# Transposed tokens by way of device memory in a fused norm, attention and expert kernel

**Profile.** The page is one execution under the profiler, slowest core; times in us unless marked ns, Lnnn a source line. Parts: engine busy times, 40 slices in busy tenths (PEclk is TensorE's granted clock), DMA queues, the critical chain, the costliest instruction groups (busy, mean ns, idle before and its releaser), DMA issues.

```text
span 792.0 us, 20048 instructions
## 1 busy us (share of the span) xinstructions
PE 736.3 (93%) x6588; PEld 679.2 (86%) x6588; DVE 585.5 (74%) x1025; ACT 500.9 (63%) x881; POOL 278.0 (35%) x223
## 2 busy tenths in 40 slices
PE   2948899999999888999999999999999999999957
PEld 1426678888887688999999999999999999999957
DVE  5766577777777676778778778778788778788545
ACT  3832234334333566877877877877877877877780
POOL 0012333333333004353453453453443443443420
PEclk9987999999999988999999999999999999999989
DMA  8995333333334385788888888788888888886249
GB/s 288 354 351 154 115 101 105 99 103 100 110 106 135 112 319 174 180 246 236 211 249 229 216 252 227 214 255 218 223 251 210 235 251 213 230 249 177 35 105 333
DMA packets 89047, 157.85 MB, mean 199 GB/s; under 512 B 26496, under 2 KB 66560, under 8 KB 78976
## 3 DMA queue, kind: packets, MB, share of 16 engines
q1 hardware_dynamic: 74720, 138.87, 54.2%
q0 software_dynamic: 14304, 18.69, 14.6%
HBM read 111.67 MB, written 37.37 MB: 188 GB/s over the span
## 4 chain that ended last, share of the span: by engine, by line
PE 86%; DVE 5%; issue 3%; DMA 2%; ACT 1%; another core or an unknown queue 1%; POOL 0%; SPq 0%; POOLq 0%; DVEq 0%; ACTq 0%
PE ps L825 28%; PE ps L623 26%; PE ps L679 6%; PE ps L730 5%; PE ps L753 3%; PE ps L692 3%; PE ps L703 2%; PE ps L877 2%; PE ps L717 2%; PE ps L741 2%; PE ps L641 2%; PE ps L764 1%; PE ps L711 1%; DMA xn<-x 1%; PE ps L670 1%
## 5 line engine op out<-in xcount | busy, mean ns | idle before, releaser
L825 PE MATMUL ps<-arena_r 128*128 128x256 f32 x1872 | 235.2, 286 | 4.8 <-DVE arena_r L1114 3.9
L825 PEld LDWEIGHTS ps<-arena_r 128*128 128x128 f32 x1872 | 231.5, 195 | 5.3 <-issue 5.3
L623 PE MATMUL ps<-arena_r 128*128 128x256 f32 x1872 | 233.8, 284 | 0.0
L623 PEld LDWEIGHTS ps<-arena_r 128*128 128x128 f32 x1872 | 226.8, 192 | 0.0
L426 POOL TENSOR_TENSOR fence_out<-eps_col 128x1 f32<-128x1 f32 x39 | 78.7, 2017 | 284.3 <-DVE arena_f L1127 284.3
L480 ACT ACTIVATE arena_r<-arena_f 128x2048 fp32r<-128x2048 f32 x78 | 145.4, 1920 | 4.6 <-DMA arena_f<-w 4.6
L428 POOL DMA_INDIRECT sum_rows<-arena_f,pair_slot x78 | 123.6, 1585 | 18.1 <-issue 17.0
L562 ACT ACTIVATE arena_f<-ps,arena_f 128x256 f32<-128x256 f32 x156 | 65.5, 472 | 91.9 <-PE ps L825 71.1
L1143 DVE TENSOR_TENSOR arena_r<-arena_f,arena_r 128x2048 fp32r<-128x2048 f32 x39 | 89.4, 2293 | 34.7 <-ACT arena_r L480 34.7
L1053 DVE TENSOR_TENSOR arena_f<-ps,cst 128x512 f32<-128x512 f32 x128 | 84.7, 684 | 23.0 <-PE ps L730 18.7
L1155 DVE TENSOR_TENSOR arena_r<-arena_f,arena_r 128x512 fp32r<-128x512 f32 x78 | 56.0, 718 | 55.8 <-ACT arena_r L570 54.6
(11 more groups left out here) (132 smaller groups left out, 852.8 us busy)
## 6 DMA issues: line engine op xcount, KB each, us to landing
arena_f<-w SPq DMA_DIRECT2D x78, 1024.0 KB
xs_rows<-spare_rows SPq DMA_DIRECT2D x39, 258.0 KB, 4.6
arena_f<-xs_rows SPq DMA_DIRECT2D x39, 258.0 KB, 3.8
pair_chunk<-xn SPq DMA_DIRECT2D x32, 256.0 KB, 2.5
arena_f<-b SPq DMA_DIRECT2D x39, 128.0 KB, 4.4
xn<-x SPq DMA_DIRECT2D x8, 512.0 KB, 8.6
x_chunk<-xn SPq DMA_DIRECT2D x32, 128.0 KB
arena_f<-sum_rows SPq DMA_DIRECT2D x8, 512.0 KB, 7.6
```

The source lines that it names most:

```text
L623: last = pe.matmul(out_ap, lhs(a), rhs(b), start=start and n == 0, stop=stop and n == 2, **kw)
L825: last = pe.matmul(ps[:, 2 + hp, o * SLOT:(o + 1) * SLOT], w1_r[par][:, a, at:at + P], xs_r[:, b, k * SLOT:(k + 1) * SLOT], start=(m == 0 ...
```

**Timings so far.**

| what | before |
|---|---|
| median of 3 | 794.28 us (791.51 to 796.57) |
| the profiled execution | 793.88 us, its span 792.0 us |
| TensorE busy | 736.3 us (93%) |
| VectorE / ScalarE / GpSimd busy | 585.5 / 500.9 / 278.0 us |
| 0 to 60 us: TensorE busy, DMA | 33.77 us, 331 GB/s |
| 60 to 100 us: TensorE busy | 17.36 + 17.57 us |
| 100 to 270 us: TensorE, VectorE, ScalarE busy | 167.54, 127.74, 66.42 us |
| TensorE waits before L730 for the rows of the routing (L1019) | 9.1 us, once |
| token transposes L670, matmuls | 64, median 273 ns each |
| token transposes' share of the chain, 100 to 262 us | 3.5% |
| DMA issues, KB each | x 8 x 512, constants 642, weights of the projections 256 + 512 + 256, spare rows 39 x 258, token loads 32 x 128 |

**Reference program.**

```python
xn = _layernorm(x)
# retention attention: 16 heads of 16, one decay per head, causal
q, k, v = xn @ W_q.T, xn @ W_k.T, xn @ W_v.T            # split into heads
decay[h, i, j] = gammas[h] ** (i - j) if i >= j else 0
attn = einsum('bihd,bjhd->bhij', q, k) * decay / sqrt(16)
y = einsum('bhij,bjhd->bihd', attn, v)
yn = (y - mean) / sqrt(var + EPS)                        # per sequence and head
att = (yn * gn_weight + gn_bias) @ W_o.T
# experts: top 2 of 8, softmax weights
probs = softmax(xn @ gate_w.T + gate_b)
h = relu(xn @ w1[e] + b1[e]); y_e = h @ w2[e] + b2[e]
ffn = sum over the token's top 2 of probs[e] * y_e
return x + att + ffn
```

**Modification.** The head stores each group's transposed tokens to a new tensor in device memory, `xt_rows`, in two stores a group. The copies of a group wait for the stores of the group two before. The chunks load from `xt_rows`, and the token transposes in the chunks are gone; the high and the low part are made from the loaded chunk. The spare rows are stored in fives behind each group's stores instead of in one loop, and the first chunks' loads wait for the stores of the first groups. Later loads wait for the low part (`xt_l`) instead of the transposes (`xt_psum`).

```diff
+    xt_rows = nc.dram_tensor("xt_rows", [NT, P, KC * P], F32).ap()
...
             def tokens_stage(n, par):
-                sp.dma_start(x_chunk[par][:], xn[:, bass.ds(n, 1), :].rearrange("p a d -> p (a d)")).then_inc(s[f"xc{par}"], 16)
+                sp.dma_start(x_chunk[par][:], xt_rows[bass.ds(n, 1)].rearrange("a p d -> (a p) d")).then_inc(s[f"xc{par}"], 16)
...
-            sp.wait_ge(s["ln_xn"], 1)
-            tokens_stage(0, 0)
-            tokens_stage(1, 1)
-            sp.wait_ge(s["spare"], 1)
-            with sp.Fori(0, NS) as sl:
+            def transposed_out(g, par):
+                sp.wait_ge(s["ln_t_sb"], KC * (g + 1))
+                for k in range(KC):
+                    sp.dma_start(xt_rows[g * GRP:(g + 1) * GRP, :, k * P:(k + 1) * P].rearrange("t p i -> p t i"),
+                                 x_grp_t[:, par, k].rearrange("p (t i) -> p t i", t=GRP)).then_inc(s[f"xt_out{par}"], 16)
+
+            def spare_out(sl):
                 sp.dma_start(xs_slots[bass.ds(sl, 1)].rearrange("a p d -> (a p) d"),
                              spare_rows[:].rearrange("p j d -> p (j d)")).then_inc(s["spare_rows_out"], 16)
+
+            sp.wait_ge(s["spare"], 1)
+            for g in range(NG):
+                transposed_out(g, g % 2)
+                for sl in range(g * 5, min(g * 5 + 5, NS)):
+                    spare_out(sl)
+                if g == 1:
+                    sp.wait_ge(s["xt_out0"], 16 * KC)
+                    tokens_stage(0, 0)
+                    tokens_stage(1, 1)
...
-            sp.wait_ge(s["ln_xn"], NG)
-            sp.wait_ge(s["xt_psum"], 1)
+            for par in range(2):
+                sp.wait_ge(s[f"xt_out{par}"], 16 * KC * NG // 2)
+            sp.wait_ge(s["xt_l"], 1)
             tokens_stage(2, 0)
...
-                    wait(sp, s["xt_psum"], i + 2)
+                    wait(sp, s["xt_l"], i + 2)
                     tokens_stage(i + 3, 1 - par)
...
             def ln_copies(g, par):
                 wait(act, s["ln_logit_psum"], g - 1)
+                wait(act, s[f"xt_out{par}"], 16 * KC * (g // 2))
...
             def tokens_high(n, par):
-                act.wait_ge(s["xt_psum"], n + 1)
+                act.wait_ge(s[f"xc{par}"], (n - par) * 8 + 16)
...
-                nc.scalar.activation(xt[:, par, 0], ps[:, 4, 0:D], ACT.Copy).then_inc(s["xt_h"], 1)
+                nc.scalar.activation(xt[:, par, 0], x_chunk[par][:], ACT.Copy).then_inc(s["xt_h"], 1)
...
-            def x_transposes(n, par):
-                pe.wait_ge(s[f"xc{par}"], (n - par) * 8 + 16)
-                wait(pe, s["v"], n)
-                for k in range(KC):
-                    last = pe.transpose(ps[:, 4, k * P:(k + 1) * P], x_chunk[par][:, k * P:(k + 1) * P], ident)
-                last.then_inc(s["xt_psum"], 1)
-
             def key_value_projection(n, par):
+                wait(pe, s["v"], n)
                 pe.wait_ge(s["xt_h"], n + 1)
                 pe.wait_ge(s["xt_l"], n + 1)
...
-                V.tensor_tensor(xt[:, par, 1], ps[:, 4, 0:256], xt[:, par, 0].bitcast(F32), ALU.subtract).then_inc(s["xt_l"], 1)
+                V.tensor_tensor(xt[:, par, 1], x_chunk[par][:], xt[:, par, 0].bitcast(F32), ALU.subtract).then_inc(s["xt_l"], 1)
...
+            for par in range(2):
+                dve.wait_ge(s[f"xt_out{par}"], 16 * KC * NG // 2)
             V.memset(state_f, 0.0).then_inc(s["st_f"], 1)
```

More of the change, by code:

```diff
@@ L262, in build @@
             "route dve_route route_exp route_mask route_psum rows_done route_done tables_done "
-            "xc0 xc1 rc0 rc1 xt_psum xt_h xt_l kv_psum q_psum k_f q_f v kt_psum qt_psum k_t q_t q_diag "
+            "xc0 xc1 rc0 rc1 xt_out0 xt_out1 xt_h xt_l kv_psum q_psum k_f q_f v kt_psum qt_psum k_t q_t q_diag "
             "s_psum s_f y_psum across_done u_psum st_t st_f y_t y_stats "
@@ L662, in _, with key_value_projection @@
                 ln_step(g, g % 2)
-            def x_transposes(n, par):
-                pe.wait_ge(s[f"xc{par}"], (n - par) * 8 + 16)
+            def key_value_projection(n, par):
                 wait(pe, s["v"], n)
-                for k in range(KC):
-                    last = pe.transpose(ps[:, 4, k * P:(k + 1) * P], x_chunk[par][:, k * P:(k + 1) * P], ident)
-                last.then_inc(s["xt_psum"], 1)
-            def key_value_projection(n, par):
                 pe.wait_ge(s["xt_h"], n + 1)
@@ L774, in chunk @@
                     across(i, par)
-                if within(i + 2, NT):
-                    x_transposes(i + 2, par)
                 if within(i + 1, NT):
@@ L792, in _ @@
             pe.wait_ge(s["ln_logit"], NG)
-            x_transposes(0, 0)
             pe.wait_ge(s["w_split_h"], 3)
@@ L804, in _ @@
             key_transposes(0, 0)
-            x_transposes(1, 1)
             query_transposes(0, 0)
```

**Outcome.** The edit cost 2.1% of the run time.

| what | before | after |
|---|---|---|
| median | 793.35 us (10 runs) | 809.23 us (9 runs) |
| ratio after / before, 95% interval | | 1.0208 (1.0186 to 1.0230) |
| the profiled execution's span | 792.0 us | 809.5 us |
| start of the last group's copies in the head | 39.6 us | 49.3 us |
| rows of the routing made (start of the first cast) | 61.4 us | 70.2 us |

The kernel is 2.1% slower. Of the 17.5 us between the spans of the two profiled executions (the medians are 15.9 us apart), 8.8 lie in the head, 7.5 in the stretch of the chunks, 1.2 behind it. TensorE's granted clock was 1.00, its 2.4 GHz level, from 100 to 250 us in both traces, so the clock has no part in what the chunks lost there.

A forecast was written before the change was run, and what follows sets the result against it. The prediction took the head's full DMA queue (355 GB/s) to delay the routing, and VectorE's queries to set the chunks' pace. Sum: 794.3 + 8.7 (head) - 1 (chunks) = about 802 us, range 793 to 811.

The forecast's parts named there:

- the sign: Whole kernel: slower by over 1% given chance 0.47, within 1% 0.44, faster by over 1% 0.09.
- the head: Head: group 7's copies wait for store 5, queued behind spare rows in full DMA engines; 8.7 us late, passed on whole.
- the chunks: All 32 chunks: removing the token transposes gains 1 us, as TensorE then stands idle until the same query transposes.
- The removed transposes were off the path: Chunks: query transposes wait for VectorE's queries anyhow, so the token transposes' own 32 x 0.25 = 8 us are not gained.
- the head's sum: Head: 1.82 MB or 5.1 us a group puts store 5 near 48.3; 48.3 - 39.6 = 8.7 us late.
- The named way to the other side: Head and chunks: stores drain quicker, costing 2 us, while TensorE gains the transposes' 8 us; 788 us, no separate chance given.

**Why the prediction was right on the sign and the head, and wrong on the chunks.**

The prediction said 802 us, from 8.7 us lost in the head and 1 us gained in the chunks. The kernel took 809.2 us, 15.9 more than the 793.35 before. The head cost what was forecast. The step that failed is the one on the chunks: 7.5 us were lost there instead of 1 gained. The measured time still lies inside the stated range of 793 to 811 us, but that is luck as far as the chunks go, since nothing in the sum or in its alternatives stood for this loss.

- **The removed transposes were off the path: right.** The claim was that TensorE's query transposes wait for VectorE's scaled queries anyhow, so that the 32 x 0.25 = 8 us of the token transposes can't be gained. In the changed kernel they follow 0.04 to 0.06 us on the end of the queries in all 32 chunks, with TensorE idle for 0.23 us ahead of them in the chunk shown. An undisturbed chunk takes 6.00 us in the kernel before, with the transposes, and 6.02 us in the changed kernel without scatters. Two transposes a chunk put back into the changed kernel left its time as it was (1.0199 of before, against 1.0208).
- **The head: right in cause, near in size.** The copies of group 7 were forecast 8.7 us late, because they wait for stores that stand in a full DMA queue behind five spare rows each. They were 9.7 us late (39.6 to 49.3 us), and the rows of the routing, and with them the first chunk, 8.8 us (61.4 to 70.2). With the spare rows behind all the stores those copies were on time at 39.5 us; with four buffers instead of two for a group's transposed tokens they started at 40.9. By the Trainium skill (DMA: Bandwidth & Descriptors, Queues, rings and completion order) each DMA engine consumes a queue's descriptors in ring order. The run with the spare rows last agrees: with none of them ahead in the queue, the stores no longer held up the copies.
- **What the head's sum left out.** The prediction followed one path, by way of the routing. There is a second one: the queue itself has 4.2 MB more to move before the first chunks' loads have their turn. With four buffers the rows were made at 61.7 us, but the first loads for the scatter landed at 78.5 us (67.7 before, 76.9 changed), so this path is about as long as the other. The kernel still took 1.0133 of before: taking away the wait in the head brought only about 6 us, chunks included, with up to 1.8 us spent on another wait that the four buffers needed.
- **The chunks: wrong.** The prediction took it that a chunk keeps its pace once the transposes are known to be off the path. It looked at what the change removes from TensorE, and not at the line in the same diff where SyncE's wait moves from the transposes to the low part. SyncE issues its DMAs in order, so this wait holds not only the token load but also the loads for the scatter behind it: they are issued 4.24 us behind the start of a chunk's scaled keys instead of 2.40. GpSimd's indirect DMAs follow, and now fall upon the inner products and the scores, where TensorE mostly stands still until about 0.5 us after one of them has ended. The score block grew from 1.34 to 1.82 us and the period of a chunk from 6.39 to 6.69.
- **How that is shown.** This one wait changed in the kernel before made it 0.88% slower (about 7 us), with a period of 6.81 us. The changed kernel without GpSimd's indirect DMAs in the chunks (the slots then hold spare rows alone), SyncE as late as ever, ran chunks of 6.02 us and took 0.9902 of before. The changed kernel with the loads for the scatter issued ahead of the late wait had a period of 6.11 us and took 0.9999 of before, head and all.
- **The named way to the other side** (8 us of transposes gained, 2 us lost in the head, 788 us) did not occur; what the chunks had to give lay in the scatters.

The main cause of the measured outcome is thus twofold: 8.8 us in the head by the stores' place in a full queue, and 7.5 us in the chunks by scatters that a moved wait of SyncE pushed into the scores. Putting only the second right gives back about 2.1% (1.0208 to 0.9999), more than it had lost against the kernel before, as the scatters stand better in that order than they did there (a period of 6.11 us against 6.39, with 6.00 undisturbed).

What stays open: which part of an indirect DMA holds TensorE up, GpSimd's making of it or the transfer it starts, since the run without scatters takes both away; and whether the transposes put back cost a little after all. In that trace a chunk is 0.11 us longer than in the changed kernel's, but on that chip the kernel before was 4.5 us slower too, and the ratios show no difference.

**What to carry to other kernels.**

When a change swaps the semaphore that a queue waits on, list everything that the queue issues behind that wait, and place each in the consumer's period; here the other DMAs behind the wait cost 7.5 us, nearly as much as the 8.8 of the whole head. When work is sent to a queue that is already full, sum the bytes up to each transfer that a later stage needs, not only up to the one on the path you follow: here two more buffers moved most of the delay and did not remove it. A DMA that no engine seems to wait for still has a good and a bad place in the period.

**What the hardware showed unexpectedly.**

TensorE stood still around GpSimd's indirect DMAs, in products that waited for no one. In the changed kernel's score blocks between 100 and 260 us the starts of the products have 15 gaps of 0.35 us and over (without the indirect DMAs none is longer than 0.30); 13 of them end 0.49 to 0.56 us after an indirect DMA's end (157.58 after 157.04, 170.91 after 170.39). In the kernel before with only SyncE's wait moved all 17 such gaps end 0.53 to 0.60 us after one. What waits for TensorE was late too: ScalarE began to copy the inner products' output 1.29 us after their end on average, against 0.31 before and 0.25 without scatters.

The Trainium skill (SBUF — State Buffer, SBUF: two separate sides) says of the on-chip memory that only the port pair shared by GpSimd and VectorE causes contention and that "PE, ACT, and DVE's dedicated pair never wait on anyone". The measurement differs at least in effect: without the indirect DMAs every chunk of the changed kernel took 6.02 us, with them those between 100 and 260 us took 6.37 to 7.08. Whether the memory's ports, the signals or something else carries it, no run here shows.
